# Moving side 0's shift store and shift loads forward between the stack loads of a pipelined attention kernel

### What is the reference?

```python
def cross_attn(xcat):
    xn = (xcat - mu) * rsqrt(var + LN_EPS) * ln_g + ln_b
    x1, x2 = split(xn, 2, axis=0)
    q, k, v = x1 @ Wq.T + bq, x2 @ Wk.T + bk, x2 @ Wv.T + bv      # 8 heads of 8
    attn = softmax(einsum('bhid,bhjd->bhij', q, k) * scale)
    return einsum('bhij,bhjd->bhid', attn, v).reshape(b_, n_, 64) @ Wo.T + bo
h = cross_attn(concat(x_origin, x_emap)) + cross_attn(concat(x_origin, x_lbp))   # side 0, side 1
h = h + attention(layernorm(h))      # one head, 250 rows, rows masked where q or k is 0
h = h + expert_ffn(layernorm(h))     # top 1 of 32 experts
```

### What was edited?

Side 0's shift store is issued after the first four stack loads (term 0) instead of after eight, and its two shift loads after the second four (term 1) instead of after all twelve. Term 2's four stack loads come last. All transfers, their sizes, semaphores and counts stay as they are.

```diff
                 if on("A"):
                     wait(sp, parts_stored, a * (16 * PARTS_DMAS) + 16 * PARTS_DMAS)
-                    for term in range(2):
-                        load_terms(term, (k - 1) % BUFS)
+                    load_terms(0, (k - 1) % BUFS)
                 if on("B"):
                     shift_store(0, b)
                 if on("A"):
+                    load_terms(1, (k - 1) % BUFS)
+                if on("B"):
+                    shift_load(0, b, (k - 2) % BUFS)
+                if on("A"):
                     load_terms(2, (k - 1) % BUFS)
-                if on("B"):
-                    shift_load(0, b, (k - 2) % BUFS)
```

More of the change, by code:

```diff
@@ L341, in iteration @@
                 if on("A"):
-                    load_terms(2, (k - 1) % BUFS)
+                    load_terms(1, (k - 1) % BUFS)
                 if on("B"):
                     shift_load(0, b, (k - 2) % BUFS)
+                if on("A"):
+                    load_terms(2, (k - 1) % BUFS)
             run(iteration, sp.Fori)
```

### What did one profiled run look like?

How to read it: one execution, slowest core, us unless ns; L and a number is a source line. 1 busy time by engine, 2 the same in 40 slices (tenths; PEclk the granted TensorE clock), 3 DMA queues, 4 the chain that set the end, 5 groups by cost and what they waited for, 6 DMA issues and landing times.

```text
span 1460.4 us, 41555 instructions
## 1 busy us (share of the span) xinstructions
PE 1273.1 (87%) x14235; PEld 863.1 (59%) x14235; DVE 944.1 (65%) x1973; ACT 895.1 (61%) x1677; POOL 800.3 (55%) x1860
## 2 busy tenths in 40 slices
PE   3679889889988998989899988998998899889976
PEld 1235666666666665666566665666665666666654
DVE  3446667776766776667667766666776677666621
ACT  1146666666666676666666766666666666666651
POOL 2245656565655565656565655555565566556331
PEclk9798999998999999999999999999999999999985
DMA  2122222222221222222222222221222222222100
GB/s 51 45 61 50 50 62 64 55 51 55 63 48 49 63 61 51 52 60 62 47 51 63 62 49 50 63 52 46 62 61 45 54 63 60 48 54 60 32 6 6
DMA packets 143107, 76.23 MB, mean 52 GB/s; under 512 B 91444, under 2 KB 142901, under 8 KB 143066
## 3 DMA queue, kind: packets, MB, share of 16 engines
q1 hardware_dynamic: 143066, 75.70, 21.9%
HBM read 51.60 MB, written 24.06 MB: 52 GB/s over the span
## 4 chain that ended last, share of the span: by engine, by line
DMA 39%; SPq 24%; PE 16%; issue 8%; POOL 8%; DVE 3%; ACT 1%; POOLq 0%; ACTq 0%; DVEq 0%
DMA zd<-z_parts 19%; DMA shift_parts<-sh_rows 12%; SPq L296 12%; SPq L299 8%; DMA q_stack<-shift_parts 6%; PE exp_bank L392 4%; POOL z_parts L1059 4%; POOL z_parts L1056 4%; SPq L327 3%; PE max_bank L377 3%; DVE z_rest L896 2%; PE m L455 2%; PE m L454 2%; SPq L286 1%; PE m L416 1%
## 5 line engine op out<-in xcount | busy, mean ns | idle before, releaser
L870 DVE TENSOR_REDUCE neg_max<-max_bank 125x4 f32<-125x1000 f32 x512 | 613.7, 1199 | 366.3 <-PE max_bank L377 361.3
L679 ACT ACTIVATE probs<-exp_bank 125x1000 f32<-125x1000 f32 x512 | 514.7, 1005 | 173.1 <-PE exp_bank L392 160.5
L392 PE MATMUL exp_bank<-q_stack,k_stack 51*125 51x250 bf16 (+1 forms) x2048 | 224.3, 299 | 125.5 <-DMA q_stack<-shift_parts 124.0
L406 PE MATMUL o_bank<-probs,v_aug 125*32 125x250 f32 x4096 | 289.1, 402 | 0.0
L377 PE MATMUL max_bank<-k_stack,q_stack 48*125 48x250 bf16 x2048 | 211.2, 285 | 8.8 <-DMA k_stack<-zd 6.7
L392 PEld LDWEIGHTS exp_bank<-q_stack,k_stack 51*125 51x125 bf16 (+1 forms) x2048 | 110.7, 139 | 175.5 <-DMA q_stack<-shift_parts 92.0
L1021 POOL TENSOR_TENSOR st<-st,minus_half 125x2 f32<-125x2 f32 (+1 forms) x192 | 175.0, 912 | 15.0
L406 PEld LDWEIGHTS o_bank<-probs,v_aug 125*32 125x32 f32 x4096 | 111.8, 114 | 92.5 <-issue 47.9
L1018 POOL TENSOR_TENSOR st<-st,eps_sum 125x2 f32<-125x2 f32 (+1 forms) x192 | 38.1, 198 | 211.4 <-DVE st L863 211.4
L377 PEld LDWEIGHTS max_bank<-k_stack,q_stack 48*125 48x125 bf16 x2048 | 123.8, 141 | 27.1 <-DVE neg_max L870 8.5
L690 ACT ACTIVATE hidden<-m 128x500 f32<-128x500 f32 x128 | 75.3, 588 | 80.1 <-PE m L428 80.1
(11 more groups left out here) (138 smaller groups left out, 2122.1 us busy)
## 6 DMA issues: line engine op xcount, KB each, us to landing
zd<-z_parts SPq DMA_DIRECT2D x128, 140.6 KB, 4.2
x_in<-x SPq DMA_DIRECT2D x64, 187.5 KB
k_stack<-zd SPq DMA_DIRECT2D x128, 93.8 KB
k_stack<-zd SPq DMA_DIRECT2D x128, 62.5 KB
q_stack<-zd SPq DMA_DIRECT2D x128, 46.9 KB
q_stack<-shift_parts SPq DMA_DIRECT2D x256, 5.9 KB
q_stack<-zd SPq DMA_DIRECT2D x128, 31.2 KB
k_stack<-zd SPq DMA_DIRECT2D x128, 31.2 KB
```

Of the source, the lines that this page charges most:

```text
L392: last = pe.matmul(exp_bank[0:P, par, kt * NT:(kt + 1) * NT], k_stack[k][at:at + rows, side, pair, kt * P:(kt + 1) * P], q_stack[k][at:at ...
L406: last = pe.matmul(o_bank[32 * j:32 * j + 32, side * NT:(side + 1) * NT], v_aug[k][:, side * R + kt, head, :], probs[:, head, kt, :], star ...
L679: act.activation(probs[:, head:head + 2].rearrange("p h k q -> p h (k q)"), exp_bank[0:P, :, 0:R * NT], ACT.Exp, scale=SCALE).then_inc(exp ...
L870: dve.tensor_reduce(neg_max[:, side].rearrange("p r (m g) -> p m r g", g=PAIRS)[:, :, :, pair], max_bank[0:P, :, 0:R * NT].rearrange("p m ...
```

### How long did it take before?

| what | value |
|---|---|
| median of 3 runs | 1463.68 us (1462.12 to 1475.42) |
| profiled execution: its time, its span | 1462.17 us, 1460.4 us |
| TensorE matmuls, weight loads: busy | 1273.1 us (87%), 863.1 us (59%) |
| VectorE, ScalarE, GpSimd: busy | 944.1 us (65%), 895.1 us (61%), 800.3 us (55%) |
| mean granted TensorE clock | 0.932 of full speed |
| DMA: share of 16 engines, mean rate | 21.9%, 52 GB/s |
| chain that ended last: DMA, SyncE's queue, TensorE | 39%, 24%, 16% of the span |
| of it: zd store, shift store, shift loads | 19%, 12%, 6% |

### What did the forecast say?

The prediction took the once-per-batch chain through SyncE's queue to bound the kernel. A gain of 0.8 us in 63 turns takes 50 us off 1463.7, giving 1413 us, range 1390 to 1447.

### Did it help?

The edit saved 2.3% of the run time.

| | median | runs |
|---|---|---|
| before | 1462.13 us | 1455.19 to 1475.42, 10 runs |
| after | 1429.53 us | 1424.87 to 1430.63, 10 runs |

The ratio is 0.977, 95% interval 0.9735 to 0.9798: 33 us or 2.3% faster. The time lies in the range of 1390 to 1447 us, 17 us above the predicted 1413 us. The profiled execution after took 1431.52 us, its span is 1429.7 us, and the mean granted TensorE clock is 0.938 (0.932 before).

What follows compares the result with a forecast made beforehand.

Steps and rivals of the forecast that it cites:

- The chain runs once per turn through zd store, eight stack loads, shift store, shift loads and the exp pair.: SyncE's queue, about 21 us per batch: TensorE's wait for shift loads, 1.94 us in each of 64 batches, 124.0 us.
- The store need not wait at its new place and is hidden behind four loads.: Side 0's shift store, issued at 731.98 instead of 734.24, ends its 3.01 us at 735.0, behind loads issued by 734.9.
- The shift loads land 2.3 us earlier.: SyncE's queue: the second shift load lands at about 736.7 instead of 739.0, 1.46 us after about 735.3.
- The gain is capped by the last four stack loads, now behind the shift loads.: End of SyncE's queue in a turn: the last stack load is issued at about 736.8 instead of 736.07.
- The last stack load lands 1.5 to 1.9 us after its issue, so the gain is 0.6 to 1.0 us per turn.: Last stack load lands at 738.3 to 738.7, and the first max pair starts then instead of at 739.3.
- 1.0 us is left because TensorE is busy until then.: TensorE in the turn read is busy until 738.01, so only 1.0 us of the shift loads' earlier landing is gained.

### Why was the prediction right, and where its size was off?

TensorE begins a turn with an exp pair, which needs side 0's shift rows (stored to DRAM and loaded back), and then a max pair of the next batch, which needs all twelve stack loads (terms 0, 1 and 2, four each).

The main cause: with the store moved forward, its landing of about 3 us is spent while four stack loads that are needed anyway are issued. In the turn shown it ended at 597.24, those issues at 597.15, so that of its 3 us hardly 0.1 is left in the loop of 21 us that runs from zd store to zd store. The first max pair of a turn, through which the next zd store is made, starts 0.52 us earlier (9.31 instead of 9.83 us after the zd stores' landing, mean of 63 turns), and the turn fell from 21.07 to 20.55 us: 33 us in 63 turns, as measured (1462.1 to 1429.5 us).

Step by step:

- *The chain runs once per turn through zd store, eight stack loads, shift store, shift loads and the exp pair.* Right: 124.0 us of TensorE's waits before were for the shift loads, 60.4 us after. (There were 61 of these waits, not one for each of 64 batches.)
- *The store need not wait at its new place and is hidden behind four loads.* Right, nearly. It was issued 2.55 us after the first stack load instead of 4.83. The shift loads followed 3.07 us behind it on average, 0.16 us more than the 2.91 us before; four issues did not quite cover the landing in every turn.
- *The shift loads land 2.3 us earlier.* Not borne out. They were issued 2.1 us earlier (5.62 instead of 7.74 us), but the exp pair began only 1.12 us earlier. Where it waited it was still for them, in 49 places of the trace. In one turn the second was issued at 597.58 and the exp pair began at 600.15: 2.57 us, where the landing after a pause of the queue had been 1.46 us.
- *The gain is capped by the last four stack loads, now behind the shift loads.* Right, and it is what sets the size. The last one was issued at 7.28 us, against about 7.4 forecast (736.8 less 729.42, the first one's issue in that turn), and 6.67 before.
- *The last stack load lands 1.5 to 1.9 us after its issue, so the gain is 0.6 to 1.0 us per turn.* This is the term that was mis-sized. The max pair started 2.03 us after that issue. In the loop before nothing showed this landing, as the max pair came 3.16 us after the issue; I read it from the DMA engines' running dry in one stretch. In one turn of the kernel after they moved nothing from 600.25 us on, and the landing came at 600.85. The trace before did show the landing once, at the pipeline's filling, where the last stack load took 2.27 us; the prediction did not use it. The gain is 0.52 us per turn, not 0.8: 33 us, not 50. With 2.27 us the same sum would have given 0.2 us per turn, some 13 us, too little, as this landing took less in the loop.
- *1.0 us is left because TensorE is busy until then.* Of no account: TensorE was done at 7.48 us on average, 1.8 us before the max pair.

The last stack load's landing does not hang on the bytes of the loads in the middle (term 1) being still under way: with the shift loads ahead of term 2 but the store late, only the small store had been issued in the 2.9 us before the shift loads and the last four stack loads, and the max pair still came 1.97 us after the last stack load's issue. The Trainium skill, "DMA: Bandwidth & Descriptors", section "Anatomy of one DMA — SWDGE (gpsimd) path", gives a transfer issued by GpSimd a fixed cost of about 2.0 us, most of it until the last byte is confirmed landed, and bytes / 436e3 on top. These loads are issued by SyncE; carried over to them, the page makes an estimated 2.07 us for the last stack load (31.2 KB), and the trace's 2.03 us agree with it. For a shift load of 5.9 KB the same estimate is 2.01 us, and there the trace does not agree: after a pause of the queue it took 1.46 us. So the fixed cost is not shown to hold for this queue.

That the issues of one queue are on the path, one after the other, was shown by adding two of them. With two more loads of 5.9 KB ahead of the last four stack loads, which nothing in TensorE waits for, the last stack load went out 0.61 us later, the max pair started 0.58 us later, and the kernel took 1466.9 us: all of the gain was lost. So the change had its price: its two shift loads cost the last stack load 0.61 us of issue.

Neither half of the change gives the whole gain alone. With only the store moved forward and the shift loads last, as before, the kernel took 1437.0 us, beside 1458.1 us of the kernel before in the same measurement (ratio 0.985, 0.9795 to 0.9898): some two thirds of the gain. There the last transfer of the queue is a shift load, the exp pair waits for it until 9.23 us, and the max pair comes behind, at 9.52. With only the shift loads moved ahead of the last four stack loads, and the store still behind eight, the kernel took 1598.6 us: the queue then stands still for the store's landing, and the last stack load with it (issued at 9.34 us, max pair at 11.30). So the early store brings most of the gain. The early shift loads bring the rest (the intervals of the two ratios just touch, at 0.98, but the max pair starts 0.21 us earlier with them), as the exp pair is then done when the last transfer lands, and only the max pair has to follow it. They are safe only since the store is early.

What stays open: why the shift loads took some 2.5 us from issue to the exp pair behind the second four stack loads, 1.9 us behind the last four and 1.5 us after a pause. The larger the loads just ahead, the longer it took, which fits a queue of bytes, but no run changed those bytes alone. It had no part in the outcome here as the max pair came later still.

### What carries over to other kernels?

Where one queue issues a chain store, wait, load and also independent loads, put the store as early as its data allow, fill its landing with independent issues, and count what each entry does to the last one that the consumer needs. Follow every transfer that the next link waits for, not only the one that the profile names: one that now has 1 us of slack becomes the wait as soon as the other is moved. A landing that the loop hides may show where the pipeline fills and its consumer has nothing else to wait for: here 2.27 us there and 2.0 in the loop, where the time at which the DMA engines fell idle gave 1.5 to 1.9.

### What did the runs show of the hardware that was not expected?

- The last stack load of 31.2 KB had landed 2.0 us after its issue in three different orders (2.03, 1.97 and 2.00 us to the max pair), in one of them with no other load in the 2.9 us ahead of its group.
- A small load of 5.9 KB landed 1.46 us after its issue when SyncE's queue had paused for 0.9 us before, and 1.93 us when it came directly behind four stack loads.
- With the store late and the shift loads ahead of the last four stack loads, TensorE's first max pair came 1.47 us later in each turn and its waits for the shift and stack loads grew from 130.7 to 171.1 us. The mean granted clock fell from 0.932 to 0.874, and the same matmuls were busy for 1371.5 us instead of 1273.1. Of the 132 us that the turns lost, 39 lie behind the max pair's start. It is one run, so what the clock answers to, and how much of the 39 us is its doing, stays open.
